# A transformer block's down-weight preparation: the chunk part of a Hadamard transform by an fp32 product and a DRAM round trip, in place of GpSimd butterflies

## The chip, the core and the metric

The kernel runs on one core of one Trainium2 chip. The metric is the device time of one execution in microseconds; lower is better. The five engines of the core (TensorE or PE, VectorE or DVE, ScalarE or ACT, GpSimd or POOL, and SyncE or SP, which here issues all DMAs) run their own instruction streams and meet at semaphores.

## The reference, cut to what matters

The block is an AdaLN layer over x (4 batches, 2048 tokens, 512 channels): a layer norm with modulation, a linear-attention-like mixer (three projections, a decayed cumulative sum, a norm over a whole batch, an output projection), a residual, a second modulated norm, and an FFN whose hidden vector of 2048 goes through a normalised Hadamard transform before the down projection:

```
hidden = silu(h @ W1.T) * (h @ W3.T)
hidden = fwht(hidden)              # along the 2048 hidden channels, times 1/sqrt(2048)
out = hidden @ W2.T
```

The kernel applies the transform to the weights instead: it transforms the 2048 rows of W2 transposed once and multiplies the plain hidden vector by the result. A transform of length 2048 is one over 16 chunks of 128 rows (the chunk part) and one of length 128 inside each chunk.

## The kernel before, in words

All products that matter are fp16 pairs: each operand is split into a high and a low half, and a product is three matmuls (high-high, high-low, low-high).

**Stages.** The 16 tiles of 512 tokens (4 batches of 4) go through phase 1 (`phase1` on each engine). PE's work in a tile is four channel groups c = 0 to 3 of three projections each (36 matmuls of 128x512 for a group, L1473 to L1475), and the output projection of the tile one batch earlier (48 matmuls, L1625 to L1627; called Wo below). After group 1 PE transposes the next tile (16 small ones, L1481), and ACT (L752, L754) and DVE (L1053) turn it into operands. Batches 1 and 2 also prepare the FFN's W1 and W3. Batch 3 prepares W2 ("w2" in the code), one slice of 128 of the 512 columns per tile. A last call of `phase1` (b = 4, called the tail below) does only Wo of batch 3's four tiles and starts the second norm. Then the FFN runs for some 1800 us.

**The order around the change, batch 3, tile t.** SP loads slice t of W2 (L403, 1 MB, in 512 B pieces) into `stage_a` when PE has read the slice before (`had_ready`). POOL runs four steps of butterflies (`butterflies(t, 0..3)`, L626 and L628, each an fp32 tensor_tensor of 128x1024), back and forth between `stage_a` and `stage_b`; their order on POOL is written out by hand: steps 0 and 1 after the state products c = 1 and 2 (L653), step 2 after c = 3, step 3 after the residual adds of the tile (L679). In tile t + 1, after group 0, PE waits for Wo's banks to be read and for the butterflies, and runs `hadamard_slice(t)` (L1517: four fp32 matmuls of 128x512 with the 128x128 Hadamard matrix, which appear as eight in the trace). ACT's `split_w2(t)` brings the result to `stage_b` with its scale and writes high halves; POOL's `combine_w2(t)` and `low_w2(t)` (L554 to L571), in group 1, make the sums and low halves; ACT's `high_t(t)` lies between; SP stores the pieces (`store_w2`, L452). The slice of tile 3 goes through `hadamard_slice` in the tail, at its tile 1.

**What else is queued.** POOL computes the power for the next layer norm (L528) after the state products, for which DVE's normalisation (L1049) waits; DVE's eviction of Wo (L1351) is behind that, and PE's `hadamard_slice` waits for this eviction too. DVE's order in a group is: product k v from PSUM (L1275), weighting (L1280), scan (L1288), statistics of the group before (L1203, which waits for POOL's L653).

**Memory.** `stage_a`, `stage_b` and `stage_t` are 8 KB per partition each.

The slice product and its waits, before:

```python
def hadamard_slice(t):
    pe.wait_ge(had_in, 16)
    pe.wait_ge(butterfly, 8 * (t + 1))
    for i in range(4):
        nc.tensor.matmul(ps[i][:, :], had, stage_a[:, T * i:T * (i + 1)], start=True, stop=True
                         ).then_inc(had_ready, 1)
```

Of the kernel before, what the change touches and what calls it, by code (L numbers as in the profile page):

```python
# [21 lines left out]
ALU = mybir.AluOpType  # L22
# [8 lines left out]
P = 128  # L31
# [30 lines left out]
def adaln_block_kernel(nc, x, w_att, w13, w2t, c_t, w_mod, columns, identity, hadamard, out):  # L62
    with ExitStack() as ctx:
# [32 lines left out]
        stage_t = place(102, [P, 2048])  # L96
        stage_h = place(192, [P, 7168], F16)
# [31 lines left out]
        ones = place(207, [P, P])  # L129

# [15 lines left out]
        bound_tmp, w2_scale = few(4), few(1)  # L146
# [74 lines left out]

        x_tiles = x.rearrange("(n c p) d -> n p c d", c=TC, p=P)
# [4 lines left out]
        w2_cols = w2t.rearrange("(j p) (g d) -> g p j d", p=P, d=P)  # L227
# [66 lines left out]
        butterfly = sem("butterfly")  # L294
# [45 lines left out]
        def _(sp):  # L340
# [12 lines left out]
            sp.dma_start(had, hadamard).then_inc(had_in, 16)  # L353

# [31 lines left out]
            def phase1(b, wo, prep, last=False):  # L386
                for t in range(TPB):
# [20 lines left out]
                    if prep == "max":  # L408
# [5 lines left out]
                        if t >= 2:  # L414

                            sp.wait_ge(mod_ready, 6)
                            sp.dma_start(xr[t - 2], x_tiles[t - 2]).then_inc(xr_in[t - 2], 16)
                    if prep == "w2" and t > 0:
                        store_w2(t - 1)
# [93 lines left out]
        def _(pool):  # L513
# [101 lines left out]
            def butterflies(t, i):  # L615


                if i > 0:
                    pool.wait_ge(butterfly, 8 * t + 2 * i)
                else:  # L620
                    pool.wait_ge(prep2_in, 16 * (t + 1))
                    waits(pool, prep2_lo, 3 * t)
                src, dst = (stage_a, stage_b) if i % 2 == 0 else (stage_b, stage_a)
                src = src.rearrange("p (a two h) -> p a two h", two=2, h=P << i)
                dst = dst.rearrange("p (a two h) -> p a two h", two=2, h=P << i)
                nc.gpsimd.tensor_tensor(dst[:, :, 0, :], src[:, :, 0, :], src[:, :, 1, :], ALU.add  # L626
                                        ).then_inc(butterfly, 1)
                nc.gpsimd.tensor_tensor(dst[:, :, 1, :], src[:, :, 0, :], src[:, :, 1, :], ALU.subtract  # L628
                                        ).then_inc(butterfly, 1)

            def phase1(b, qkv, wo, prep, last=False):
                for t in range(TPB):
                    n = b * TPB + t
                    if qkv:
# [8 lines left out]
                        for c in range(KC):  # L643
# [14 lines left out]
                            if prep == "w2" and c > 0 and not (c == KC - 1 and t == TPB - 1):  # L658
                                butterflies(t, c - 1)
                        if not (last and t >= TPB - 2):  # L660
                            power1(n + 2)
                        if t == TPB - 1:
                            if prep == "w2":
                                butterflies(t, 2)
                    if prep == "w13":
                        combine_w13(n)
                    if last and t == TPB - 1:
                        batch_coefficients(b)
                        butterflies(t, 3)
# [14 lines left out]
                    if prep == "w2" and t < TPB - 1:  # L684
                        butterflies(t, 3)
# [54 lines left out]
        def _(act):  # L740
# [70 lines left out]
            def split_w2(t):  # L811

                for i in range(4):
                    act.wait_ge(had_ready, 4 * t + i + 1)
                    copy(stage_b[:, T * i:T * (i + 1)], ps[i][:, :], w2_scale).then_inc(had_read, 1)
# [4 lines left out]
                else:  # L820
# [4 lines left out]
                     ).then_inc(prep2_hi, 1)  # L825

# [26 lines left out]
            def phase1(b, qkv, wo, prep, last=False):  # L853
                for t in range(TPB):
# [18 lines left out]
                    for c in range(KC):  # L873
# [19 lines left out]
                        if c == 1 and prep == "max" and t == 0:  # L893
                            weight_high(3)
                        if c == 2 and wo and t == 0:
# [130 lines left out]
        def _(dve):  # L1026
# [141 lines left out]
            def ffn_scales():  # L1168
# [16 lines left out]
                done(nc.vector.tensor_tensor(un_w2, col(unscale, S_HID), col(unscale, S_W2), ALU.mult))  # L1185
                nc.vector.tensor_scalar(w2_scale, col(scale, S_W2), float(H) ** -0.5, None, ALU.mult
# [34 lines left out]
            def batch_variance(b, bank):  # L1221
# [3 lines left out]
                nc.vector.tensor_scalar(gn_var, ps[bank][:, 1:2], 1.0 / P, EPS, ALU.mult, ALU.add).then_inc(gn_stat, 1)  # L1225

# [611 lines left out]
```

## Time and profile before

| | |
|---|---|
| median of 3 runs | 2691.97 us (2691.47 to 2692.84) |
| profiled execution | 2691.96 us, its span 2690.2 us |
| PE / DVE / ACT / POOL busy | 95% / 67% / 41% / 41% of the span |
| mean granted clock of TensorE | 0.979 of full |
| batch 3 and the tail | about 587 to 878 us of the span |

The profiled execution is as long as the median run. Its span runs from the first to the last instruction; 1.8 us lie around it.

### The profile page before, as it was taken

The page shows a single profiled execution, that of the slowest core. Times are in us where ns is not written, and L with a number is a line of the kernel's source. Part 1 is how long each engine was busy: PE and PEld are TensorE (multiplying, and loading weights), DVE is VectorE, ACT ScalarE, POOL GpSimd, SP SyncE. Part 2 cuts the span into 40 slices and gives each one's busy share as a digit, 9 for nine tenths or more (in the row PEclk, how much of TensorE's full clock was granted, in tenths as well). Part 3 has the DMA queues.
Part 4 walks back from the last instruction along what each step waited for, and adds up shares of the span by engine and source line. Part 5 has one row for each costly group of instructions (what it writes and reads, how often), then busy time and mean ns, then how long its engine had stood idle before and what let it go on. Part 6 is the DMA issues. An engine that isn't in the chain of part 4 may idle for free.

```text
span 2690.2 us, 37296 instructions
## 1 busy us (share of the span) xinstructions
PE 2543.8 (95%) x14448; PEld 1429.0 (53%) x14448; DVE 1809.7 (67%) x2200; ACT 1111.8 (41%) x1602; POOL 1094.6 (41%) x740
## 2 busy tenths in 40 slices
PE   6999999997887999999999999999999999999998
PEld 2344444443333465664646656466564655647556
DVE  7787787886656667575666756657666675766655
ACT  3235435534325435434443533534344353354432
POOL 0124454557786434333523523342352343334323
PEclk8999999998899999999999999999999999999999
DMA  7233233242333532532432352253234235324321
GB/s 267 102 134 106 90 141 130 90 169 76 100 106 151 214 109 96 190 109 86 155 142 101 105 186 97 98 196 113 82 127 170 96 106 188 110 95 160 107 89 67
DMA packets 99716, 340.21 MB, mean 126 GB/s; under 512 B 6996, under 2 KB 22612, under 8 KB 92248
## 3 DMA queue, kind: packets, MB, share of 16 engines
q1 hardware_dynamic: 99544, 337.84, 35.6%
q8 instruction: 117, 1.92, 0.3%
q14 instruction: 55, 0.45, 0.0%
HBM read 282.21 MB, written 55.60 MB: 126 GB/s over the span
## 4 chain that ended last, share of the span: by engine, by line
PE 64%; POOL 6%; DVE 3%; DMA 3%; issue 3%; ACT 1%; POOLq 0%; DVEq 0%; ACTq 0%
PE bank L1653 12%; PE bank L1657 12%; PE bank L1655 12%; PE bank L1727 7%; PE bank L1730 7%; PE bank L1729 7%; DMA arena<-w_scratch 3%; PE bank L1481 1%; POOL arena L679 1%; POOL arena L628 1%; DVE arena L1053 1%; PE bank L1475 1%; PE bank L1473 1%; PE bank L1474 1%; PE bank L1517 1%
## 5 line engine op out<-in xcount | busy, mean ns | idle before, releaser
L1653 PE MATMUL bank<-arena 128*128 128x512 f16 x1792 | 681.6, 380 | 32.3 <-DMA arena<-w_scratch 13.4
L1657 PE MATMUL bank<-arena 128*128 128x512 f16 x1792 | 681.5, 380 | 0.0
L1655 PE MATMUL bank<-arena 128*128 128x512 f16 x1792 | 681.0, 380 | 0.0
L742 ACT ACTIVATE arena<-bank 128x512 f32<-128x512 f32 (+1 forms) x486 | 289.2, 597 | 891.9 <-PE bank L1657 719.9
L1730 PE MATMUL bank<-arena 128*128 128x256 f16 x1792 | 488.5, 273 | 0.0
L1729 PE MATMUL bank<-arena 128*128 128x256 f16 x1792 | 488.5, 273 | 0.0
L1727 PE MATMUL bank<-arena 128*128 128x256 f16 x1792 | 488.5, 273 | 0.0
L742 ACT ACTIVATE arena<-arena 128x512 f16<-128x512 f32 (+4 forms) x392 | 356.5, 950 | 149.8 <-POOL arena L713 59.1
L708 POOL TENSOR_TENSOR arena<-arena 128x512 f32<-128x512 f32 x64 | 95.1, 1486 | 656.5 <-DVE arena L1376 457.0
L1473 PE MATMUL bank<-arena 128*128 128x512 f16 x768 | 297.7, 388 | 43.9 <-DVE arena L1275 25.3
L1653 PEld LDWEIGHTS bank<-arena 128*128 128x128 f16 x1792 | 175.8, 98 | 241.5 <-DMA arena<-w_scratch 16.4
L1474 PE MATMUL bank<-arena 128*128 128x512 f16 x768 | 297.1, 387 | 0.0
L1475 PE MATMUL bank<-arena 128*128 128x512 f16 x768 | 296.7, 386 | 0.0
L1657 PEld LDWEIGHTS bank<-arena 128*128 128x128 f16 x1792 | 175.7, 98 | 213.0 <-issue 2.7
L1655 PEld LDWEIGHTS bank<-arena 128*128 128x128 f16 x1792 | 175.8, 98 | 203.3 <-issue 2.5
L735 POOL TENSOR_TENSOR arena<-arena 128x512 f32<-128x512 f32 x128 | 160.9, 1269 | 133.3 <-DVE arena L1431 133.3
L1410 DVE TENSOR_TENSOR arena<-arena,bank 128x512 f32<-128x512 f32 x128 | 88.0, 687 | 182.3 <-PE bank L1657 182.3
L653 POOL TENSOR_TENSOR arena<-arena 128x512 f32<-128x512 f32 x64 | 87.3, 1365 | 263.2 <-ACT arena L885 118.8
L1053 DVE TENSOR_TENSOR arena<-arena 128x512 f16<-128x512 f32 x128 | 158.4, 1268 | 45.8 <-ACT arena L754 23.7
L1727 PEld LDWEIGHTS bank<-arena 128*128 128x128 f16 x1792 | 175.3, 98 | 25.3
L1729 PEld LDWEIGHTS bank<-arena 128*128 128x128 f16 x1792 | 175.3, 98 | 25.3
L711 POOL TENSOR_TENSOR arena<-arena 128x512 f32<-128x512 f32 x64 | 90.5, 1414 | 237.1 <-DVE arena L1423 237.1
(152 smaller groups left out, 3779.0 us busy)
## 6 DMA issues: line engine op xcount, KB each, us to landing
arena<-w_scratch SPq DMA_DIRECT2D x128, 896.0 KB, 4.5
arena<-w_scratch SPq DMA_DIRECT2D x112, 512.0 KB, 3.3
arena<-x SPq DMA_DIRECT2D x32, 1024.0 KB, 5.3
arena<-x_scratch SPq DMA_DIRECT2D x32, 1024.0 KB, 7.0
x_scratch<-arena SPq DMA_DIRECT2D x16, 1024.0 KB, 3.9
out<-arena SPq DMA_DIRECT2D x16, 1024.0 KB, 5.4
w_scratch<-arena SPq DMA_DIRECT2D x8, 1792.0 KB, 7.0
arena<-w SPq DMA_DIRECT2D x8, 1024.0 KB, 7.9
```

What stands on the lines that cost most here:

```text
L735: nc.gpsimd.tensor_tensor(channels(x1[u], tp, h), channels(x1[u], tp, h), two_chunks(act1[tp]), ALU.add).then_inc(y_done, 1)
L742: return nc.scalar.activation(dst, src, ACT.Copy, scale=scale)
L1053: return nc.vector.tensor_tensor(dst[:, T:2 * T], src, dst[:, 0:T], ALU.subtract)
L1473: nc.tensor.matmul(psum, a_hi, b_hi, start=(i == 0), stop=False)
L1474: nc.tensor.matmul(psum, a_hi, b_lo, start=False, stop=False)
L1475: last = nc.tensor.matmul(psum, a_lo, b_hi, start=False, stop=(i == len(pairs) - 1))
L1653: nc.tensor.matmul(psum[:, :], buf[:, kk, 2 * w, :], hop[:, h, 2 * kk, :], start=(first and kk == 0), stop=False, skip_group_check=True)
L1655: nc.tensor.matmul(psum[:, :], buf[:, kk, 2 * w, :], hop[:, h, 2 * kk + 1, :], start=False, stop=False, skip_group_check=True)
L1657: end = nc.tensor.matmul(psum[:, :], buf[:, kk, 2 * w + 1, :], hop[:, h, 2 * kk, :], start=False, stop=(last and kk == 1), skip_group_chec ...
L1727: nc.tensor.matmul(out_half, hi, w[:, :, q, 0, :], start=(first and q == 0 and tc == 0), stop=False, skip_group_check=True)
L1729: nc.tensor.matmul(out_half, hi, w[:, :, q, 1, :], start=False, stop=False, skip_group_check=True)
L1730: end = nc.tensor.matmul(out_half, lo, w[:, :, q, 0, :], start=False, stop=(last and q == PAIRS - 1), skip_group_check=True)
```

## The change

Slice t of W2 is loaded with 16 neighbouring rows per partition. PE then applies the whole chunk part by one fp32 product per bank with a 128x128 matrix (the 16x16 Hadamard matrix, times an 8x8 identity), in the same tile, after group 2. ACT and DVE bring the result out of PSUM as a scaled fp16 pair into `stage_m`, which lies on `stage_a`; SP stores it to DRAM and loads it back with the rows of a chunk across the partitions. `hadamard_slice` becomes eight fp16 matmuls. POOL's butterflies go. Cut to its core:

```diff
+        stage_m = place(86, [P, HC, 2, P], F16)
+        mix = place(84, [P, P])
+        had_half = place(84.5, [P, P], F16)
+        w2_mid = nc.dram_tensor("w2_mid", [H, 2 * P], F16).ap()
-        w2_cols = w2t.rearrange("(j p) (g d) -> g p j d", p=P, d=P)
+        w2_cols = w2t.rearrange("(p s) (g d) -> g p s d", p=P, d=P)
 # SP: at the start
             sp.dma_start(had, hadamard).then_inc(had_in, 16)
+            sp.dma_start(mix, mixing).then_inc(mix_in, 16)
 # SP: phase1, after the load of the tile ahead, before store_w2(t - 1)
+                    if prep == "w2":
+                        sp.wait_ge(mid_hi, 4 * (t + 1))
+                        sp.wait_ge(mid_lo, 4 * (t + 1))
+                        sp.dma_start(w2_mid.rearrange("(p s) e -> p (s e)", p=P),
+                                     stage_m.rearrange("p s l d -> p (s l d)")).then_inc(mid_out, 16)
+                        sp.wait_ge(mid_out, 16 * (t + 1))
+                        sp.dma_start(stage_m.rearrange("p g l d -> p g (l d)"), w2_mid.rearrange("(g p) e -> p g e", p=P)
+                                     ).then_inc(mid_in, 16)
 # POOL: butterflies() and its three calls
-                            if prep == "w2" and c > 0 and not (c == KC - 1 and t == TPB - 1):
-                                butterflies(t, c - 1)
...
-                                butterflies(t, 2)
...
-                        butterflies(t, 3)
...
-                    if prep == "w2" and t < TPB - 1:
-                        butterflies(t, 3)
 # ACT
             def split_w2(t):
+                if t == 0:
+                    act.wait_ge(prep_lo, 2 * 3 * TPB)
+                else:
+                    act.wait_ge(comb2, 4 * t)
+                    act.wait_ge(prep2_lo, 3 * t - 1)
                 for i in range(4):
                     act.wait_ge(had_ready, 4 * t + i + 1)
-                    copy(stage_b[:, T * i:T * (i + 1)], ps[i][:, :], w2_scale).then_inc(had_read, 1)
+                    copy(stage_b[:, T * i:T * (i + 1)], ps[i][:, :], float(H) ** -0.5).then_inc(had_read, 1)
+            def high_mixed(t):
+                for i in range(4):
+                    act.wait_ge(mix_ready, 4 * t + i + 1)
+                    copy(stage_m[:, 4 * i:4 * i + 4, 0, :], ps[i].rearrange("p (s d) -> p s d", d=P),
+                         scale[:, S_W2:S_W2 + 1]).then_inc(mid_hi, 1)
 # ACT: phase1, in group 2, before normalise_batch of tile 0
+                        if c == 2 and prep == "w2":
+                            high_mixed(t)
 # DVE
-                nc.vector.tensor_scalar(w2_scale, col(scale, S_W2), float(H) ** -0.5, None, ALU.mult
+            def low_mixed(t):
+                for i in range(4):
+                    dve.wait_ge(mid_hi, 4 * t + i + 1)
+                    nc.vector.scalar_tensor_tensor(
+                        out=stage_m[:, 4 * i:4 * i + 4, 1, :], in0=ps[i].rearrange("p (s d) -> p s d", d=P),
+                        scalar=col(scale, S_W2), in1=stage_m[:, 4 * i:4 * i + 4, 0, :], op0=ALU.mult,
+                        op1=ALU.subtract).then_inc(mid_lo, 1)
 # DVE: phase1, in group 2, after the statistics of group 1
+                            if prep == "w2" and c == 2:
+                                low_mixed(t)
 # DVE: phase1, batch 0, tile 0
+                                dve.wait_ge(had_in, 16)
+                                nc.vector.tensor_copy(had_half, had).then_inc(had_cast, 1)
 # PE
+            def mixing_slice(t):
+                pe.wait_ge(mix_in, 16)
+                pe.wait_ge(prep2_in, 16 * (t + 1))
+                for i in range(4):
+                    nc.tensor.matmul(ps[i][:, :], mix, stage_a[:, T * i:T * (i + 1)], start=True, stop=True
+                                     ).then_inc(mix_ready, 1)
             def hadamard_slice(t):
-                pe.wait_ge(had_in, 16)
-                pe.wait_ge(butterfly, 8 * (t + 1))
+                pe.wait_ge(had_cast, 1)
+                pe.wait_ge(mid_in, 16 * (t + 1))
                 for i in range(4):
-                    nc.tensor.matmul(ps[i][:, :], had, stage_a[:, T * i:T * (i + 1)], start=True, stop=True
+                    nc.tensor.matmul(ps[i][:, :], had_half, stage_m[:, 4 * i:4 * i + 4, 0, :], start=True, stop=False)
+                    nc.tensor.matmul(ps[i][:, :], had_half, stage_m[:, 4 * i:4 * i + 4, 1, :], start=False, stop=True
                                      ).then_inc(had_ready, 1)
 # PE: phase1, after group 2
+                            if c == 2 and prep == "w2":
+                                if final and t == TPB - 1:
+                                    pe.wait_ge(had_read, 4 * t)
+                                else:
+                                    pe.wait_ge(h1_read, KC * (n + 2))
+                                mixing_slice(t)
 # PE: phase1, before Wo
-                        if final and t == TPB - 1:
-                            pe.wait_ge(had_read, 4 * t)
+                        if prep == "w2":
+                            pe.wait_ge(mid_hi, 4 * (t + 1))
+                            pe.wait_ge(mid_lo, 4 * (t + 1))
                         elif qkv:
                             pe.wait_ge(h1_read, KC * (n + 2))
 # host
+        "mixing": np.kron(had[0:HC, 0:HC], np.eye(P // HC, dtype=np.float32)),
```

## Rows read from the trace of the kernel before

**Rows 1.** The page's chain of work that ended last, by engine.

```profile
PE 64%; POOL 6%; DVE 3%; DMA 3%; issue 3%; ACT 1%; POOLq 0%; DVEq 0%; ACTq 0%
```

**Rows 2.** Busy time of the engines, granted clock, DMA share and GB/s by stretch.

```profile
core 0: us, PE busy (x) PEld busy (x) DVE busy (x) ACT busy (x) POOL busy (x), PEclk, DMA share, GB/s
658.00:719.00 61.00, 49.43 (x217) 22.99 (x216) 40.75 (x42) 22.94 (x31) 46.00 (x25) 0.89 0.29 99
```

**Rows 3.** Waits of PE, 595 to 880 us: in total, times, longest.

```profile
PE bank L1517 <- POOL arena L628: 33.3, 3, 13.8
```

**Rows 4.** Timeline of PE around the four slice products and the transposes.

```profile
645.44 6.04 PE L1517 MATMUL bank<-arena 128*128 128x512 f32 x8 [13.82 <-POOL arena L628]
651.32 0.38 PE L1473 MATMUL bank<-arena 128*128 128x512 f16 x1
...
659.09 1.91 PE L1481 MATMUL bank<-arena 128*128 128x128 f32 x16
660.83 0.38 PE L1473 MATMUL bank<-arena 128*128 128x512 f16 x1
...
706.23 6.36 PE L1517 MATMUL bank<-arena 128*128 128x512 f32 x8 [11.57 <-POOL arena L628]
712.43 0.38 PE L1473 MATMUL bank<-arena 128*128 128x512 f16 x1
...
763.65 6.67 PE L1517 MATMUL bank<-arena 128*128 128x512 f32 x8 [7.87 <-POOL arena L628]
770.15 0.38 PE L1473 MATMUL bank<-arena 128*128 128x512 f16 x1
...
822.82 3.60 PE L1517 MATMUL bank<-arena 128*128 128x512 f32 x8
826.25 0.38 PE L1625 MATMUL bank<-arena 128*128 128x512 f16 x1
```

**Rows 5.** Windows around the first slice product: columns as in rows 2.

```profile
645.40:651.30 5.90, 5.86 (x8) 2.48 (x9) 3.15 (x4) 2.02 (x3) 1.26 (x1) 0.59 0.44 168
651.30:659.00 7.70, 7.70 (x37) 3.56 (x36) 2.16 (x2) 3.00 (x5) 6.64 (x6) 1.00 0.48 138
```

**Rows 6.** Timeline of DVE in the tail: eviction of the first two projections.

```profile
827.43 1.40 DVE L1351 SCALAR_TENSOR_TENSOR arena<-bank,arena 128x512 f32<-128x512 f32 x2
...
840.09 1.40 DVE L1351 SCALAR_TENSOR_TENSOR arena<-bank,arena 128x512 f32<-128x512 f32 x2
```

**Rows 7.** ACT's copies out of PSUM, whole trace, this shape.

```profile
L742 ACT ACTIVATE arena<-bank,arena 128x512 f32<-128x512 f32 x80 | 55.2, 692 | 109.5 <-PE bank L1475 65.2 <-PE bank L1517 44.1
```

**Rows 8.** Timeline of POOL in tile 1, after the w2 low halves.

```profile
671.23 1.71 POOL L653 TENSOR_TENSOR arena<-arena 128x512 f32<-128x512 f32 x1
672.91 3.26 POOL L626 TENSOR_TENSOR arena<-arena 128x1024 f32<-128x1024 f32 x1
```

**Rows 9.** Timeline of DVE beside these POOL instructions.

```profile
673.95 0.66 DVE L1203 BATCH_NORM_STATS2 arena<-arena 128x6 f32<-128x512 f32 x1
674.54 0.72 DVE L1275 SCALAR_TENSOR_TENSOR arena<-bank,arena 128x512 f32<-128x512 f32 x1
675.40 1.32 DVE L1280 SCALAR_TENSOR_TENSOR arena<-arena 128x512 f32<-128x512 f32 x1
676.76 3.25 DVE L1288 TENSOR_TENSOR_SCAN arena<-arena 128x512 f32<-128x512 f32 x1
```

**Rows 10.** DMA issues of the whole trace: KB each, median us to landing.

```profile
x_scratch<-arena SPq DMA_DIRECT2D x16, 1024.0 KB, 3.9
arena<-w2t SPq DMA_DIRECT2D x8, 1024.0 KB, 5.5
```

**Rows 11.** DMA issues, 590 to 600 us: the load of W2's slice 0 (issued at 595.15).

```profile
arena<-w2t SPq DMA_DIRECT2D x1, 1024.0 KB, 10.1
```

**Rows 12.** Timeline of SP and PE: that load's issue, and group 2 of tile 0.

```profile
595.15 0.38 SPq L403 DMA_DIRECT2D arena<-w2t  x1
...
597.79 0.38 PE L1473 MATMUL bank<-arena 128*128 128x512 f16 x1
```

More of the change, by code:

```diff
@@ L59, in waits, with adaln_block_kernel @@
         eng.wait_ge(sem, count)
-def adaln_block_kernel(nc, x, w_att, w13, w2t, c_t, w_mod, columns, identity, hadamard, out):
+def adaln_block_kernel(nc, x, w_att, w13, w2t, c_t, w_mod, columns, identity, hadamard, mixing, out):
     with ExitStack() as ctx:
@@ L145, in adaln_block_kernel @@
         bound, pow2, recip2, scale, unscale = few(8), few(8), few(8), few(8), few(8)
-        bound_tmp, w2_scale = few(4), few(1)
+        bound_tmp = few(4)
         un_qkv, un_o, un_gate, un_up, un_w2 = few(1), few(1), few(1), few(1), few(1)
@@ L293, in adaln_block_kernel @@
         prep2_in = sem("prep2_in")
-        butterfly = sem("butterfly")
+        mix_in = sem("mix_in")
+        mix_ready = sem("mix_ready")
+        mid_hi = sem("mid_hi")
+        mid_lo = sem("mid_lo")
+        mid_out = sem("mid_out")
+        mid_in = sem("mid_in")
+        had_cast = sem("had_cast")
         had_ready = sem("had_ready")
@@ L613, in combine_h @@
                 nc.gpsimd.tensor_tensor(t4, b21, t2, ALU.subtract).then_inc(h2_sum, 1)
[L615 to L629, printed above, removed]
             def phase1(b, qkv, wo, prep, last=False):
@@ L657, in phase1 @@
                                 nc.gpsimd.partition_all_reduce(peak_o, peaks_o, P, RMAX).then_inc(peak_all, 1)
-                            if prep == "w2" and c > 0 and not (c == KC - 1 and t == TPB - 1):
-                                butterflies(t, c - 1)
                         if not (last and t >= TPB - 2):
                             power1(n + 2)
-                        if t == TPB - 1:
-                            if prep == "w2":
-                                butterflies(t, 2)
                     if prep == "w13":
@@ L1184, in ffn_scales @@
                 done(nc.vector.tensor_tensor(un_up, un_gate, col(scale, S_HID), ALU.mult))
-                done(nc.vector.tensor_tensor(un_w2, col(unscale, S_HID), col(unscale, S_W2), ALU.mult))
-                nc.vector.tensor_scalar(w2_scale, col(scale, S_W2), float(H) ** -0.5, None, ALU.mult
+                nc.vector.tensor_tensor(un_w2, col(unscale, S_HID), col(unscale, S_W2), ALU.mult
                                         ).then_inc(later_scales, 1)
```

## Prediction

> **What bounds the kernel now.** I read the page's chain of waits first: PE holds 64% of the chain, POOL 6% [rows 1]. So PE's queue sets the time nearly everywhere, and the question is where it doesn't. The windows show one such stretch, batch 3: in the 61 us of a tile period PE is busy 49.4 us, POOL 46.0, and the granted clock averages 0.89 [rows 2]. The list of waits names the cause: inside batch 3 PE waits three times, 33.3 us in all, for the last butterfly L628 [rows 3]. The timeline shows each in its place: 13.82, 11.57 and 7.87 us, always ahead of `hadamard_slice` [rows 4]. The reader should also see what follows a wait. The slice product after the first takes 645.44 to 651.32, 5.88 us, the next 6.20 and 6.50, but the fourth, in the tail, with no wait ahead of it, takes 822.82 to 826.25, 3.43 us [rows 4]. The granted clock of the first is 0.59, of the products right behind it 1.00 [rows 5]: the first ran mostly at 1.2 GHz because PE had stood still, the fourth at 2.4. The waits thus cost their own length and some 2.5 us more each.
>
> **What is removed from PE's queue.** The three waits, 33.26 us [rows 4]. The three slow slice products, 5.88 + 6.20 + 6.50 = 18.58 us [rows 4]. Together 51.84 us. The fourth product (3.43 us) is dealt with below.
>
> **What is added to it.** Four `mixing_slice`, each four fp32 matmuls of 128x512, the form of the old slice product. If nothing waits ahead of them they run as the fourth one did: 3.43 us each, 13.72 us. (Bounds: 3.43 and, after a stall, 6.50 us [rows 4].) Three new `hadamard_slice` of eight fp16 matmuls each: group 1 is 36 such matmuls and takes 651.32 to 659.09, 7.77 us, so 0.216 us each [rows 4], 1.73 us for a slice, 5.19 us for three. Sum added 18.91 us.
>
> **The tail.** Its slice product shrinks from 3.43 to 1.73 us. I count nothing for it: there DVE evicts one projection after another in a chain of its own, at 827.43 and 840.09 [rows 6], while PE's projection after the slice product ends at about 826.25 + 48 x 0.216 = 836.6, 3.5 us ahead of its eviction. What is late next is the same DVE chain. Bounds: 0 and 1.7 us.
>
> **The sum.** 51.84 - 18.91 = 32.93 us less, if every added wait is covered. From the profiled execution's 2691.96 us this gives 2659.0 us; the median of the runs shown is 2691.97, so both bases are the same.
>
> **The cover of each added step.** I take tile 1 and count from H, the end of its slice product (651.32 before). PE after the change: group 1 to H + 7.8, transposes to 9.5 (659.09 to 660.83 is 1.74 us [rows 4]), group 2 to 17.3, mixing to 20.7, group 3 to 28.5, Wo (48 x 0.216 = 10.4) to 38.9, group 0 of the next tile to 46.7, then the next `hadamard_slice`.
>
> Load of W2's slice: it is issued when `hadamard_slice` is done, as before, lands 5.5 us later [rows 10], and mixing wants it at H + 17.3. In tile 0 it is tight: issued at 595.15 [rows 12], 10.1 us under way beside the W1/W3 store [rows 11], so in by 605.3, and group 2 ends at 597.79 + 7.77 = 605.6 [rows 12]. Cost 0 to 1 us.
>
> ACT's high halves: four copies of 0.69 us [rows 7], each a step behind its bank, so done at about H + 21.4. Behind them on ACT stands the copy of v of group 3, which isn't ready before group 3 has run a third, 2.6 us. In tile 0 the eight activations of `normalise_batch` stand behind them and start some 3.5 us later; PE needs the first only after group 3, itself 3.4 us later. Cost 0.
>
> DVE's low halves stand behind the statistics of group 1, which wait for POOL's L653. That one ends at 671.23 + 1.71, the statistics at 674.61 [rows 8, 9], or H + 23.3; nothing in the change moves this, since POOL's sums and low halves of W2 stand ahead of it as before. Then four instructions with one operand in PSUM. Their nearest row is L1275, the same form out of the same kind of bank, 0.72 us [rows 9]. So 3 us, done at H + 26.3. PE's Wo wants them at H + 28.5: 2.2 us to spare. This is the thinnest cover. The other bound is 3.25 us each, as the scan took beside POOL [rows 9]: done at H + 36.3, a wait of 7.8 us. I take 0.75, because L1275 ran at 0.72 while POOL's L626 was under way from 672.91 [rows 8], and only the weighting and the scan right behind it, with all operands in SBUF, were stretched to 1.32 and 3.25 [rows 9].
>
> The Trainium skill, GPSIMD Engine Reference, in the table that opens it, says that GpSimd shares its SBUF interface with VectorE and that this bites instructions with two SBUF inputs (or a two-port mode); the low halves have one in SBUF and one in PSUM, so by that rule they stay at 0.75, and the trace's pair of 0.72 and 3.25 agrees. Were it wrong for them, the sum would be the rival's below.
>
> The round trip: 1 MB out in 8 KB pieces, as the store of x1, 3.9 us, and 1 MB back in 512 B pieces, as W2's load, 5.5 us, 10.1 at worst [rows 10, 11]. With half a microsecond for each issue: from H + 26.3 to H + 36.7, at worst 41.3. `hadamard_slice` wants it at H + 46.7: 5 to 10 us to spare.
>
> The Trainium skill, DMA: Bandwidth & Descriptors, its table of the two cost components and the text on where the 2 us go, speaks against such a trip: it puts the completion of a write to HBM at most of a fixed 2 us and warns of a long delay there; its fit (2.0 us + bytes / 436 per ns) gives 4.4 us a way, an estimate of 8.8 for both beside the rows' 9.4, so the sum would be the same, 2659.
>
> SP's queue: the wait for the low halves now holds `store_w2` of the slice before, the x1 store and the x reload. The first is wanted by ACT only after the next `hadamard_slice`, and the x1 store waits for the adds after Wo anyway. Cost 0; if the stores slow the load back, its worst row covers it.
>
> POOL loses 32 instructions of the size of L626, 3.26 us at the longest shown [rows 8]. That frees its power instruction and DVE's eviction of Wo, for which `hadamard_slice` also waits. Worth nothing beyond the 33 us, since PE then sets the pace, but it is what makes the cover hold. At the start, one small load and one cast of 128x128 (under 0.7 us [rows 7]) lie beside ACT's and DVE's preparation: 0 to 0.7.
>
> **The rivals.** A change under 0.2% (5.4 us) can't be told from none here.
>
> 1. All covered, 2659.0 us. Chance 0.74. Its own range is 2656 (the tail's 1.7 us comes too, and the waits were a little longer than shown) to 2663 (a stall of 1 to 1.5 us a tile).
> 2. The wait moves to Wo, for the low halves. At 7.8 us a tile in tiles 1 and 2 and half of it in tiles 0 and 3, whose DVE queues are lighter, that is 23 us: 2682 us; with half of that, 2671. For it: only 2.2 us of cover, on an engine whose instructions were seen to stretch fourfold. Against: the 0.72 us row, and POOL empties. Chance 0.13.
> 3. PE still waits for something on POOL. Removing the butterflies leaves combine, low halves, state products and adds there, about half of its 46 us per tile [rows 2], and PE's wait may only shrink, to 3 to 5 us per tile with a slower product behind it. 33 us less 3 x (4 + 2.5) is a gain of 13: 2678 us. For it: waits are named by the last releaser, and another may stand just behind. Against: the queue then ends well ahead of H + 46.7. Chance 0.08.
> 4. Slower than before: the round trip is late at `hadamard_slice`. Each microsecond of lateness costs three (three tiles) and brings the slow clock back, 2.5 us a tile. The gain of 33 is used up at (33 - 7.5) / 3 = 8.5 us of lateness, that is when the data lands 17 us later than the 38 to 41 worked out. At 12 us late the time is 2659 + 36 + 7.5 = 2702 us. For it: two transfers in series with three semaphore hops through SP, which also has the stores. Against: every row of such a transfer. Chance 0.03.
> 5. The change doesn't do what it says, in that the waits on L628 were not caused by the butterflies' own length but by what holds POOL ahead of them, so 2690. Only 0.02: in the timeline the butterfly follows its neighbour with no idle time [rows 8].
>
> **How the numbers follow.** The forecast is case 1. The range is to hold 8 in 10: case 1's own, 2656 to 2663, and the mild half of cases 2 and 3, up to 2672. Faster by over 0.2%, below 2686.6: cases 1, 2 and 3, 0.95. Within 0.2%: case 5 and the light end of case 4, 0.02. Slower: 0.03.
>
> **What would show it.** In the profile after: no L626/L628 on POOL and its busy time down by up to 104 us (32 x 3.26 [rows 8]); no wait ahead of `hadamard_slice`, and that slice 1.7 us; mixing 3.4 us with clock 1.00 around it; a tile period near 48.4 us in place of 61 [rows 2]; low halves near 0.75 us each and ended before group 3 is; the tail as long as before. I am wrong if PE waits for the low halves ahead of Wo, for the load back ahead of `hadamard_slice`, or if the mixing runs at the slow clock.

## The result and the profile after

The changed kernel takes 2655.9 us (median; 2654.06 to 2656.41) against 2691.88 us, a ratio of 0.9865 with a 95% interval of 0.9848 to 0.9882. Asked again in a later session it was 2656.05 us, ratio 0.9862 (0.9845 to 0.9878). The forecast was 2659.0, the range 2656 to 2672: the time lies 0.1 us below the range. The four executions lie from 2654.06 to 2656.41 us, so on which side of 2656 the median falls is chance; that the time lies some 3 us below the forecast is taken up below.

The page of the kernel after, first its busy line and then the chain of waits by engine; PE has more of the chain than in [rows 1], POOL and DVE less.

```profile
PE 2540.0 (96%) x14480; PEld 1428.9 (54%) x14480; DVE 1793.8 (68%) x2216; ACT 1119.5 (42%) x1618; POOL 1011.2 (38%) x708
...
PE 68%; POOL 4%; DMA 3%; issue 2%; DVE 1%; ACT 1%; POOLq 0%; DVEq 0%; ACTq 0%
```

PE's waits from batch 3 to the start of the FFN. The columns are total, times and longest, as in [rows 3]. The three waits for GpSimd, 33.3 us in [rows 3], are gone and no wait has come in their place inside batch 3; all but the last row lie in the tail or at its end, and that one is 0.6 us.

```profile
PE bank L1693 <- DVE arena L1268: 10.2, 1, 10.2
PE bank L1665 <- DVE arena L1064: 5.0, 1, 5.0
PE bank L1665 <- DVE arena L1374: 4.8, 6, 1.5
PE bank L1504 <- DVE arena L1060: 1.5, 1, 1.5
PE bank L1665 <- ACT arena L739: 1.4, 1, 1.4
PE bank L1560 <- DVE arena L1228: 1.1, 1, 1.1
PE bank L1504 <- DVE arena L1235: 0.6, 1, 0.6
```

The busy times of one tile period of the kernel after (columns as in [rows 2]), which answers to the 61 us of [rows 2]: 48.3 us, PE busy in all of it, clock 1.00.

```profile
638.20:686.50 48.30, 48.30 (x225) 22.86 (x224) 38.68 (x47) 24.84 (x36) 26.02 (x17) 1.00 0.52 175
```

The timeline of PE in that period. L1540 is the mixing product, L1548 and L1549 the new slice product, L1496 the next group, L1665 Wo.

```profile
636.47 0.38 PE L1548 MATMUL bank<-arena 128*128 128x512 f16 x1
...
638.20 0.38 PE L1496 MATMUL bank<-arena 128*128 128x512 f16 x1
...
655.48 3.60 PE L1540 MATMUL bank<-arena 128*128 128x512 f32 x8
658.92 0.38 PE L1496 MATMUL bank<-arena 128*128 128x512 f16 x1
...
666.69 0.38 PE L1665 MATMUL bank<-arena 128*128 128x512 f16 x1
...
684.82 0.38 PE L1548 MATMUL bank<-arena 128*128 128x512 f16 x1
```

Start to start, a slice product takes 1.73 us (636.47 to 638.20) and a mixing product 3.44 (655.48 to 658.92). The same stretch on DVE and on SP: the low halves L1241, the store L434, the load back L437, and how long that load takes.

```profile
660.83 0.66 DVE L1213 BATCH_NORM_STATS2 arena<-arena 128x6 f32<-128x512 f32 x1
661.42 2.70 DVE L1241 SCALAR_TENSOR_TENSOR arena<-bank,arena 128x512 f16<-128x512 f32 x4
```

```profile
664.19 0.34 SPq L434 DMA_DIRECT2D w_mid<-arena  x1
668.12 0.70 SPq L437 DMA_DIRECT2D arena<-w_mid  x1
```

```profile
DMA to landing us min/median/max: 6.1/6.2/6.6
```

The low halves end at 664.12, 2.6 us ahead of Wo; the pair is back by 668.12 + 6.6 = 674.7, 10.1 us ahead of the slice product at 684.82. The thinnest cover of the kernel is another one, the load of W2's first slice. In tile 0 it is issued at 596.72 and lands 10.1 us later, at 606.9, and the mixing product begins at 607.14: 0.3 us to spare, and 0.2 in after_again.

```profile
596.72 0.67 SPq L415 DMA_DIRECT2D arena<-w2t  x1
```

```profile
607.14 3.60 PE L1540 MATMUL bank<-arena 128*128 128x512 f32 x8
```

**Where the time went, by stage.** The table is worked out from the starts of three PE instructions in each trace: the sum of spreads in tile 0 of batch 3 (L1528 before), the sum of means behind that batch's last Wo (L1523 before), and the FFN's first product. "start" is the first of these, "ffn" runs to the end of the span. All kernels that were profiled stand here; the experiments are below.

```
                       start  batch 3   tail     ffn
before                 595.1    208.7   74.4   1811.9
before_again           594.7    206.4   74.6   1813.4
before_with_scratch    596.4    208.9   74.4   1811.8
warm_wait              597.0    203.5   74.5   1817.5
no_butterflies         595.8    166.7   74.3   1812.7
after                  596.7    175.3   74.3   1808.2
after_again            596.1    175.3   74.3   1808.2
mixing_twice           597.9    189.1   74.3   1817.6
trip_three_times       595.7    198.1   79.5   1808.1
ballast_on_gpsimd      595.2    197.9   76.3   1810.4
low_halves_four_times  594.2    203.9   74.5   1809.7
shift_8                595.4    177.0   74.3   1805.3
shift_24               595.7    180.5   74.3   1809.6
mixing_fp16            596.4    179.5   74.3   1810.2
```

Between the first profiles, batch 3 is 33.4 us shorter, the start 1.6 longer, the tail 0.2 shorter and the FFN 3.7 shorter, 35.7 in all, though the change edits nothing in the FFN.

### The profile page after: what moved, and what is told of

It reads as the page before. It is cut to its first block, busy times and chain, and to the rows that moved or that the text cites. A ratio compares the mean times of both kernels' runs of the same rounds, so it can differ in the third digit from the quotient of the medians.

```text
span 2654.5 us, 37386 instructions
## 1 busy us (share of the span) xinstructions
PE 2540.0 (96%) x14480; PEld 1428.9 (54%) x14480; DVE 1793.8 (68%) x2216; ACT 1119.5 (42%) x1618; POOL 1011.2 (38%) x708
## 4 chain that ended last, share of the span: by engine, by line
PE 68%; POOL 4%; DMA 3%; issue 2%; DVE 1%; ACT 1%; POOLq 0%; DVEq 0%; ACTq 0%
PE bank L1693 13%; PE bank L1697 12%; PE bank L1695 12%; PE bank L1770 7%; PE bank L1769 7%; PE bank L1767 7%; DMA arena<-w_scratch 3%; PE bank L1496 2%; PE bank L1498 2%; PE bank L1497 2%; PE bank L1504 1%; POOL arena L678 1%; PE bank L1666 1%; PE bank L1665 1%; PE bank L1667 1%
## 5 line engine op out<-in xcount | busy, mean ns | idle before, releaser
L1693 PE MATMUL bank<-arena 128*128 128x512 f16 x1792 | 680.8, 380 | 30.4 <-DMA arena<-w_scratch 11.6
L739 ACT ACTIVATE arena<-bank 128x512 f32<-128x512 f32 (+1 forms) x502 | 297.3, 597 | 887.6 <-PE bank L1697 716.3
L705 POOL TENSOR_TENSOR arena<-arena 128x512 f32<-128x512 f32 x64 | 95.1, 1486 | 652.7 <-DVE arena L1399 453.5
L1496 PE MATMUL bank<-arena 128*128 128x512 f16 x768 | 297.6, 388 | 45.6 <-DVE arena L1294 25.3
L1693 PEld LDWEIGHTS bank<-arena 128*128 128x128 f16 x1792 | 175.5, 98 | 239.7 <-DMA arena<-w_scratch 14.6
L1697 PEld LDWEIGHTS bank<-arena 128*128 128x128 f16 x1792 | 175.6, 98 | 212.4 <-issue 1.7
L1695 PEld LDWEIGHTS bank<-arena 128*128 128x128 f16 x1792 | 175.6, 98 | 202.6 <-issue 1.5
L732 POOL TENSOR_TENSOR arena<-arena 128x512 f32<-128x512 f32 x128 | 160.9, 1269 | 133.3 <-DVE arena L1454 133.3
L1433 DVE TENSOR_TENSOR arena<-arena,bank 128x512 f32<-128x512 f32 x128 | 88.0, 687 | 178.9 <-PE bank L1697 178.9
L658 POOL TENSOR_TENSOR arena<-arena 128x512 f32<-128x512 f32 x64 | 84.9, 1329 | 296.9 <-ACT arena L894 142.1
L1769 PEld LDWEIGHTS bank<-arena 128*128 128x128 f16 x1792 | 175.3, 98 | 25.4
L1767 PEld LDWEIGHTS bank<-arena 128*128 128x128 f16 x1792 | 175.4, 98 | 25.2
L1770 PEld LDWEIGHTS bank<-arena 128*128 128x128 f16 x1792 | 175.3, 98 | 20.3
L1443 DVE TENSOR_TENSOR arena<-arena,bank 128x512 f32<-128x512 f32 x128 | 87.9, 686 | 143.3 <-PE bank L1697 142.9
```

The source lines that it names most:

```text
L705: nc.gpsimd.tensor_tensor(s3, x, y, ALU.subtract).then_inc(s_done, 1)
L732: nc.gpsimd.tensor_tensor(channels(x1[u], tp, h), channels(x1[u], tp, h), two_chunks(act1[tp]), ALU.add).then_inc(y_done, 1)
L739: return nc.scalar.activation(dst, src, ACT.Copy, scale=scale)
L1496: nc.tensor.matmul(psum, a_hi, b_hi, start=(i == 0), stop=False)
L1693: nc.tensor.matmul(psum[:, :], buf[:, kk, 2 * w, :], hop[:, h, 2 * kk, :], start=(first and kk == 0), stop=False, skip_group_check=True)
L1695: nc.tensor.matmul(psum[:, :], buf[:, kk, 2 * w, :], hop[:, h, 2 * kk + 1, :], start=False, stop=False, skip_group_check=True)
```

## The experiments

**The two kernels again, for their stages.** No edit.

> The kernel before, unchanged, for its stage times. From the start of the FFN (first product after the tail's last wait) to the end it took 1811.9 us in the first profile, against 1808.2 us in the changed kernel, though nothing there was edited. Theory 1 (those 3.6 us come from how short waits and the granted clock fall out in an execution): this run's FFN lies anywhere between 1808 and 1812, and the total within 2690 to 2693. Theory 2 (the change shortens the FFN through something it leaves behind): 1811 to 1813 again.

> The changed kernel, unchanged, for its stage times. Batch 3 from the sum of spreads (one small product after group 1 of tile 0) to the end of its last output projection was 175.3 us, 33.4 less than before: this should repeat within 0.3. FFN, theory 1 (execution to execution): 1808 to 1812. Theory 2 (left behind by the change): 1807.5 to 1808.5.

Measured: 2693.58 us (ratio 1.0001, 0.9991 to 1.001), batch 3 206.4, FFN 1813.4; and 2656.05 us, batch 3 175.3, FFN 1808.2. Batch 3 of the changed kernel repeats to a tenth of a microsecond, that of the kernel before only to 2.3 us: its third wait for GpSimd was 6.57 us this time, not 7.87. PE's waits in before_again:

```profile
PE bank L1517 <- POOL arena L628: 32.0, 3, 13.8
```

The FFN's 1813.4 lies outside the span that theory 1 gave, and 0.4 us above that of theory 2; the total lies 0.6 us above the 2690 to 2693 expected. The FFN's 1808.2 came again, so these two runs leaned to theory 2. The shifts below test it.

**Only the butterflies away.**

```diff
-                                butterflies(t, c - 1)
...
-                pe.wait_ge(butterfly, 8 * (t + 1))
+                pe.wait_ge(prep2_in, 16 * (t + 1))
```

This kernel leaves out the chunk part of the transform. ACT's waits ahead of its copies of the slice product are those of the changed kernel.

> The kernel before with the butterflies left out, so the chunk part of the transform is not computed; the slice product stays fp32 and follows the load. Theory 1 (the butterflies alone hold PE back, and the slow products are slow only for standing behind a wait): 33.3 us of waits and 18.6 - 10.3 = 8.3 us of slow clock go, 41.5 less, 2650.3 us, or 2647 if the FFN comes out short as well. Theory 2 (another GpSimd instruction stands just behind): PE still waits 3 to 5 us a tile, 2670 us.

Measured: 2651.94 us (ratio 0.9848, 0.9831 to 0.9864), 1.6 above the expected 2650.3, batch 3 166.7. Batch 3 is 42.0 us shorter than in the first profile of before, from whose waits the 41.5 expected were worked out, and 39.7 shorter than in before_again. PE has no wait at the slice products, so nothing else stood behind the butterflies. The changed kernel's batch 3 is 8.6 us longer than this one's; the working gives 4 x 3.43 + 3 x 1.73 - 3 x 3.43 = 8.6. The two ends of the sum, what is removed and what is added, are thus measured apart.

**Is the slow slice product the price of standing still?**

```diff
+                                for i in range(WARM):       # 32
+                                    nc.tensor.matmul(ps[i % 4][:, :], w_rkv[:, 0, 0:P], h[:, 0, 0:T], start=True,
+                                                     stop=True)
                                 hadamard_slice(t - 1)
```

> The kernel before with 32 fp16 products of 128x512 (6.9 us at the high clock) put on PE between the wait for the evictions and the wait for the butterflies, in tiles 1 to 3; their results are overwritten. Theory 1 (a slice product is slow because PE stood still ahead of it): it takes 3.4 to 4.5 us in place of 5.9 to 6.5, 4 to 8 us less in all, 2684 to 2688. Theory 2 (it is slow for another reason, as GpSimd's and the DMAs' traffic): 5.9 to 6.5 again and 2691.9 or a little more.

Measured: 2693.36 us (ratio 0.9999, 0.999 to 1.0009). PE's timeline, the added products (L1562) and the slice product behind them:

```profile
639.79 9.88 PE L1562 MATMUL bank<-arena 128*128 128x512 f16 x32 [6.21 <-DVE arena L1352]
```

```profile
649.50 3.60 PE L1518 MATMUL bank<-arena 128*128 128x512 f32 x8
652.94 0.38 PE L1474 MATMUL bank<-arena 128*128 128x512 f16 x1
```

The slice product takes 3.44 us in place of 5.88, and those of the next two tiles 3.43 and 3.51, so theory 1 holds for its cause: with work in the wait the high clock is back ahead of it. The gain in the total that I expected did not come. In tile 1 the added products stood behind a wait of 6.2 us themselves, took 9.7 us in place of 6.9, and ran past the end of the butterflies by 2.2 us; in tile 2 the wait was 3.9 us and the overrun 1.0. Batch 3 did get 3 to 5 us shorter (203.5); the FFN, at 1817.5, took it back.

**The price of the mixing product.**

```diff
+                for i in range(4):
+                    nc.tensor.matmul(ps[i][:, :], mix, stage_a[:, T * i:T * (i + 1)], start=True, stop=True)
                 for i in range(4):
                     nc.tensor.matmul(ps[i][:, :], mix, stage_a[:, T * i:T * (i + 1)], start=True, stop=True
                                      ).then_inc(mix_ready, 1)
```

> The changed kernel with the four fp32 mixing products of a slice done twice, the second time into the same banks, which ACT and DVE then read. Theory 1 (the mixing product stands on PE's path in full, at the high clock): 4 x 3.43 = 13.7 us more than the changed kernel, 2669.7 us; the low halves and Wo move together, so no new wait. Rival (part of a mixing product lies in a wait that was there anyway): clearly less than 13 us more. Batch 3's stage 189.0 us in place of 175.3.

Measured: batch 3 189.1 us, 13.7 more and as expected. The total, 2679.72, is 10 us above the expected 2669.7, and nearly all of that is the FFN: 1817.6 us against 1808.2, with not one instruction of it changed. The start is 1.2 us longer.

**The cover of the round trip.**

```diff
+                        for extra in range(TRIPS - 1):      # TRIPS = 3
+                            sp.wait_ge(mid_out, 16 * TRIPS * t + 16 * (extra + 1))
+                            sp.dma_start(stage_m..., w2_mid...).then_inc(mid_extra, 16)
+                            sp.wait_ge(mid_extra, ...)
+                            sp.dma_start(w2_mid..., stage_m...).then_inc(mid_out, 16)
```

> The changed kernel with SP storing and reloading the pair tile two more times in each of the four slices (store 3.9 us, load back in the store's own layout about 5 us, store again, ...), so that the last load lands some 18 to 20 us later. In the changed kernel's profile of tile 1 it landed at 668.1 + 6.6 = 674.7 and was wanted at 684.8: 10.1 us to spare. Theory 1 (the trip is hidden by that much): PE waits 8 to 10 us ahead of each of three slice products and Wo's, group 0's and the tail's order stay; with 2 to 3 us of slow clock each it is 30 to 38 us more than the changed kernel, 2686 to 2694 us. Rival (the trip was already nearly exposed, or DMA traffic is what counts): 55 us or more; if PE doesn't wait for it at all: no change.

Measured: 2682.58 us, 26.5 more than the changed kernel, a little under the 30 to 38 expected. PE's waits in batch 3:

```profile
PE bank L1557 <- DMA arena<-w_mid: 18.9, 3, 7.8
```

Three waits of 6.3 us on average (3.5, 7.7 and 7.8), where I expected 8 to 10. Batch 3 is 22.8 us longer, so the clock behind the waits cost 1.3 us a tile, not the 2 to 3 that I took; the tail, which I expected to stay, is 5.2 longer. The trip was well hidden. When it isn't, each microsecond of lateness costs three, as the prediction's rival says; its 2.5 us of slow clock a tile were too many, and it left the tail out.

**The cover of the low halves.**

```diff
+                    for again in range(3):
+                        nc.vector.scalar_tensor_tensor(...).then_inc(low_again, 1)
+                        dve.wait_ge(low_again, 12 * t + 3 * i + again + 1)
                     nc.vector.scalar_tensor_tensor(
```

> The changed kernel with each of the 16 low-half instructions of the mixed slices done four times over, each behind the one before, some 10.5 us more of DVE ahead of Wo in every tile. In the changed kernel's profile the low halves of tile 1 ended at 664.1 and Wo began at 666.7, 2.6 us to spare; tile 2 the same, tiles 0 and 3 about 6 us. Theory 1 (that is all the cover there is): PE waits some 7.9 us ahead of Wo in tiles 1 and 2 and 4.5 in tiles 0 and 3, 25 us, with the slow clock behind each wait 25 to 35 us more than the changed kernel, 2681 to 2691 us. Rival (the evictions and the trip are late as well): over 40 more.

Measured: 2686.05 us, 30.0 more, inside the expected 25 to 35; batch 3 28.5 longer. PE waits ahead of Wo (L1672) in every tile, and the longest wait is 7.8 us against the 7.9 expected:

```profile
PE bank L1672 <- issue: 18.0, 3, 7.8
PE bank L1672 <- DVE arena L1065: 3.4, 1, 3.4
```

The trace puts three of them down as "issue", which means that it shows nothing that the engine waited for. In tile 1 PE's wait ends at 677.03, and the last low half ends at 676.93, so it is this one. The cover is 2.6 us, close to what was worked out (2.2), and the thinnest of the new steps inside a tile.

**What the butterflies' room on GpSimd was worth.**

```diff
+            def ballast():
+                for i in range(2):
+                    nc.gpsimd.tensor_tensor(spare, place(110, [P, 2, D]), place(114, [P, 2, D]), ALU.add
+                                            ).then_inc(spare_done, 1)
...
+                    pool.wait_ge(spare_done, spare_steps[0])
...
+                                ballast()
```

> The changed kernel with 32 tensor_tensor of 128x1024 on GpSimd at the places where the butterflies were, from and to tiles that nothing else waits for; two of a place wait for each other as before. Theory 1 (besides being waited for, the butterflies held GpSimd's queue, so that the power for the norm and with it DVE's eviction of Wo came late; without them the cover of the new steps holds): the eviction ends some 11 us behind Wo and PE waits 3 to 4 us for it ahead of each slice product, the low halves come late for Wo by 0 to 2 us, 10 to 25 us more than the changed kernel, 2666 to 2681. Rival (only the wait on the butterflies' result mattered, their room on GpSimd is free): within 3 us of 2656.

Measured: 2681.38 us, 25 us more, at the upper end. Nothing waits for the added work, and still PE waits ahead of the slice product (L1566), for DVE's eviction of Wo (L1392). The third row lies in the tail:

```profile
PE bank L1566 <- DVE arena L1392: 10.3, 2, 6.7
PE bank L1683 <- issue: 4.0, 3, 1.6
PE bank L1578 <- DVE arena L1246: 2.8, 1, 2.8
PE bank L1514 <- DVE arena L1312: 1.7, 1, 1.7
```

DVE's side of it: the normalisation L1078 waits 5.1 us for GpSimd's power instruction, and the eviction L1392 stands behind it.

```profile
691.50 1.92 DVE L1078 TENSOR_SCALAR arena<-arena 128x512 f32<-128x512 f32 x4 [5.14 <-POOL arena L551]
693.33 1.41 DVE L1392 SCALAR_TENSOR_TENSOR arena<-bank,arena 128x512 f32<-128x512 f32 x2
```

The full queue is not all that the added work does. DVE, which has the same instructions in both kernels, is busy for longer in batch 3. First the kernel after, then this one:

```profile
596.70:772.00 175.30, 174.75 (x804) 82.02 (x803) 119.80 (x144) 86.45 (x122) 81.74 (x55) 1.00 0.50 168
```

```profile
595.20:793.10 197.90, 180.40 (x803) 82.24 (x801) 147.71 (x144) 86.39 (x122) 162.93 (x84) 0.97 0.42 139
```

These are 27.9 us more on DVE. Its instructions with both operands in SBUF run longer beside GpSimd: the scans take 2.31 us on average in place of 1.74, the subtractions into fp16 1.58 in place of 0.94. How much of the loss comes from the queue and how much from the slower DVE instructions no run here separates. The low halves (L1259), with one operand in PSUM, are not among the slower ones. In tile 1 they lie whole beside the added work (L640):

```profile
672.16 4.78 POOL L640 TENSOR_TENSOR arena<-arena 128x1024 f32<-128x1024 f32 x2
```

```profile
672.85 2.71 DVE L1259 SCALAR_TENSOR_TENSOR arena<-bank,arena 128x512 f16<-128x512 f32 x4
```

So had the butterflies' results come by the new way while their load stayed on GpSimd, two thirds of batch 3's gain would be lost (22.6 of 33.4 us).

**Why is the FFN shorter: the scratch in DRAM?**

```diff
+        w2_mid = nc.dram_tensor("w2_mid", [H, 2 * P], F16).ap()
...
+                    if prep == "w2" and t == 0:
+                        sp.dma_start(w2_mid[0:P, :], place(206.5, [P, 2 * P], F16)).then_inc(mid_out, 16)
```

> The kernel before with the change's scratch tensor in DRAM declared behind the others and 64 KB written to it once, in tile 0 of batch 3. The FFN took 1808.2 us in both profiles of the changed kernel and 1811.9 to 1817.5 in four profiles of kernels without the scratch. Theory A (where the tensors lie in DRAM changes the FFN's transfers): the FFN takes 1808 to 1809 here too, total 2688 to 2690. Theory B (it is how the FFN's short waits and the granted clock fall out for a given program, not the scratch): 1811 to 1817, total within 2690 to 2696.

Measured: 2693.98 us (ratio 1.0, 0.999 to 1.0009), FFN 1811.8. Not the scratch.

**Why is the FFN shorter: its start?**

```diff
+                if t == 0:
+                    for i in range(8):                      # or 24
+                        nc.tensor.matmul(ps[i % 4][:, :], w_rkv[:, 0, 0:P], h1t[0][:, 0, 0:T], start=True, stop=True)
```

> The changed kernel with 8 more fp16 products of 128x512 (1.7 us) ahead of the mixing of tile 0; nothing else differs. Theory 1 (the FFN's length hangs on how its waits fall out in time, and moves by up to some 9 us when its start moves): batch 3 is 177.0 us, the FFN anywhere from 1808 to 1818, the total 2657.6 us plus up to 9. Theory 2 (the FFN is 1808.2 us in this kernel whatever its start, and mixing_twice's 1817.6 had another cause): 2657.6 within 1 us.

> The same with 24 more products (5.2 us). Theory 1: batch 3 is 180.5 us, the FFN anywhere from 1808 to 1818, not the same as in shift_8 for a like reason. Theory 2: 2661.1 us within 1.

Measured: 2654.48 us and 2662.15 us. Batch 3 grew by the added products (177.0, 180.5), and the FFN came to 1805.3 and 1809.6. Theory 2 wanted 2657.6 and 2661.1 us, each within 1, so shift_8, 3.1 us below, speaks against it. Theory 1's span of 1808 to 1818 was still too narrow below. That it is the start which moves the FFN is supported by this and not shown: the stage lengths come from one profile of each kernel, executions of one kernel lie up to 4.6 us apart (before_again), and the start alone doesn't order them (an FFN that began at 873.3 took 1808.1 us, one that began at 875.1 in another kernel took 1817.5). The total of shift_8, with 1.7 us more work, is 1.6 us below that of after_again, but the executions of the two overlap (2653.54 to 2656.14 and 2655.21 to 2657.37).

What the FFN's length does follow is PE's waits in it for the loads of W1 and W3. Here they are for the kernels before, after, shift_8 and mixing_twice in that order (total, times, longest):

```profile
PE bank L1653 <- DMA arena<-w_scratch: 13.4, 6, 3.3
```

```profile
PE bank L1693 <- DMA arena<-w_scratch: 11.6, 6, 2.7
```

```profile
PE bank L1696 <- DMA arena<-w_scratch: 6.3, 3, 2.1
```

```profile
PE bank L1695 <- DMA arena<-w_scratch: 16.4, 6, 3.8
```

In mixing_twice the products behind such a wait, start to start, take 0.43 us in place of 0.22 until the clock is back:

```profile
1339.92 0.61 PE L1695 MATMUL bank<-arena 128*128 128x512 f16 x1 [3.77 <-DMA arena<-w_scratch]
1340.32 0.63 PE L1697 MATMUL bank<-arena 128*128 128x512 f16 x1
...
1342.76 0.38 PE L1697 MATMUL bank<-arena 128*128 128x512 f16 x1
1342.97 0.38 PE L1699 MATMUL bank<-arena 128*128 128x512 f16 x1
```

The waits differ by 10 us between shift_8 and mixing_twice, of the FFNs' 12.3 us; the rest is the slow clock behind them. The other profiles fall nearly in line: 11.5 to 11.8 us of such waits stand with an FFN of 1808.1 or 1808.2, 10.6 to 12.5 with 1809.6 to 1810.4, 13.3 to 14.2 with 1811.8 to 1813.4, and 16.4 with 1817.5 and 1817.6, while PE's waits for ACT in the FFN are 8.6 to 8.7 us in all fourteen. What in the traffic makes these waits long or short at a given start stays open.

**An attempt at more.**

```diff
+            def high_raw(t):
...
+                copy(raw_hi, stage_a, scale[:, S_W2:S_W2 + 1]).then_inc(raw_high, 1)
+            def low_raw(t):
...
+                    nc.vector.scalar_tensor_tensor(out=raw_lo[:, at], in0=stage_a[:, at], scalar=col(scale, S_W2),
+                                                   in1=raw_hi[:, at], op0=ALU.mult, op1=ALU.subtract
...
+                        nc.tensor.matmul(ps[i][:, :], mix_half, raw_hi[:, at], start=True, stop=False)
+                        nc.tensor.matmul(ps[i][:, :], mix_half, raw_lo[:, at], start=False, stop=True
```

> An attempt at more: in tiles 1 to 3 ACT and DVE split the loaded slice into an fp16 pair ahead of the modulation of the next tile, the mixing is eight fp16 products (1.7 us in place of 3.4), and the low halves of the mixed slice no longer stand behind the statistics that wait for GpSimd. If DVE's and ACT's added work (a copy of 128x2048, 1.95 us, and four instructions of 128x512, 0.7 to 2.7 us each beside GpSimd) stays covered: 3 x 1.7 = 5.1 us less, 2651 us with the FFN as it was. If it isn't: PE waits for the split ahead of the mixing or for the low halves ahead of Wo, 2 to 6 us a tile, 2657 to 2670 us.

Measured: 2661.29 us, 5.2 more than the changed kernel; batch 3 179.5 in place of 175.3. PE's waits in batch 3: for the split (L1570 on L1255), and ahead of Wo (L1700).

```profile
PE bank L1570 <- DVE arena L1255: 3.6, 1, 3.6
PE bank L1700 <- issue: 2.4, 2, 1.4
PE bank L1570 <- ACT arena L756: 1.2, 1, 1.2
```

The 5.1 us that the shorter products give are more than spent. Here fewer PE cycles would help only if DVE and ACT had no more to do ahead of the mixing and of Wo.

## Why the prediction was right or wrong

1. **What bounds the kernel, and the wait removed** (33.26 us). Right in cause: no_butterflies removes it and nothing takes its place. In that profile it was worth some 0.5 us more: the idle time in [rows 4] starts at the modelled end of the last matmul, 0.38 us from its start, where the next one could have started 0.22 us from it, three times. The second profile of before has 32.0 us of these waits, so the agreement to half a microsecond is with the one execution that the rows come from.
2. **The slow products** (18.58 us for three). Right: 5.88 fell to 3.44 us in warm_wait, with only the work ahead of it changed.
3. **The added products** (3.43 us and 1.73 us). Right: 3.44 and 1.73 in the trace, 13.7 us for four in mixing_twice, 8.6 us between the changed kernel and no_butterflies.
4. **The tail** (counted at 0). Right: 74.3 against 74.4 us, though its slice product is 1.7 us shorter.
5. **The covers.** Low halves at H + 25.9 (26.3 said), Wo at H + 28.5, the pair back at H + 36.5 (36.7 to 41.3 said), the next slice product at H + 46.6 (46.7 said), with H = 638.20. The four low halves of tile 1 take 2.70 us and were not stretched, as the row of L1275 [rows 9] had it. In this profile GpSimd was idle for most of them; the better evidence is ballast_on_gpsimd, where the twelve of tiles 1 to 3 ran beside GpSimd's added work at 0.73 to 0.74 us each. The Trainium skill, GPSIMD Engine Reference, section Specifications, says that VectorE's instructions contend with GpSimd for SBUF when they are in a two-port mode or have two SBUF inputs. The low halves have one, so the traces agree. The load of W2's slice was mis-sized: 5.5 us said, 9.4 in tile 1, so it landed at H + 11.2, still 6.1 ahead of the mixing product. In tile 0 it was 10.1 us as said, and the 0.3 us to spare were there. The Trainium skill's fit for a DMA (DMA: Bandwidth & Descriptors, the two cost components), made from transfers that GpSimd issues, gives an estimate of 8.8 us for the two ways; the trace, in which SP issues them, has 3.9 + 6.6 = 10.5 in the slowest of the four.
6. **GpSimd's room.** Said to be worth nothing of its own but to make the cover hold. Right, and larger than it sounds: GpSimd's load, by its queue and by the slower DVE instructions beside it, is 22.6 us of batch 3 in ballast_on_gpsimd. Under this head the prediction named the queue only.
7. **What failed: the range's lower end, and with it the base of the sum.** Batch 3 was forecast to fall by 32.9 us and fell by 33.4. The sum took the rest of the span, some 2400 us, over from the one profile of before as if it stood still, a term put at nothing without a reason, and gave case 1 a range of -3 to +4 us made up of the change's own terms alone. Stretches that nobody edited moved by +1.6 us (the start) and -3.7 us (the FFN) between the first profiles, and the kernel before, asked again, took 2693.58 us in place of 2691.88. With the start and the FFN as in the first profile of before the time would have been 2658.0 us, inside the range. The FFN took 1805.3 to 1817.6 us over fourteen profiles of twelve kernels with the same FFN, which is -7 to +6 us from the 1811.9 of the first; a term of that size belonged beside the sum, and the range should have begun near 2652. Why the FFN is shorter behind this change is open; what the runs show is that it has 11.6 us of waits for the loads of W1 and W3 in place of 13.4, with slow products behind them.
8. **A slip in case 4.** It counts from "the 38 to 41 worked out", where the working has H + 36.7 to 41.3. From these the data would have to land 14 to 18.5 us later for the gain to be used up. Nothing in the forecast rests on it.

## What to carry to other kernels

A wait that a change removes from PE is worth its length plus what the products behind it lose at the slow clock, and a product that it adds costs its price at the high clock if no wait comes in ahead of it. Both could be read off the profile before, here to half a microsecond of that profile; a second profile of the same kernel was 2.3 us off, so take two. Work out for each added step when its result lands and when it is wanted, and keep the smallest differences in view: here 0.3 us for the first load and 2.6 us for the low halves. An edit that saved PE 5 us made the stage 4 us longer by spending such covers. A forecast for a long kernel needs a term for the stages that aren't edited, as they can move by several microseconds, and a gain of a few microseconds is better judged by the stage's own length than by the total.

## What the runs showed that I had not expected

The FFN of unchanged code took 1805.3 to 1817.6 us by program; in two sessions it was the same to 0.1 us for the changed kernel and 1.5 us apart for the kernel before. In the profile of shift_8, 1.7 us of added work stand ahead of an FFN that is 2.9 us shorter. The load of W2's slice was slower after the change, 7.6 to 10.1 us against 5.3 to 10.1; SP now issues it 0.5 us behind the reload of x in tile 1, where it was 7.8 us. Its cover took it: 6.1 to 9.4 us were left in tiles 1 to 3, and 0.3 in tile 0. Work on GpSimd that nothing waits for made DVE 27.9 us busier in batch 3.
